# LayerNorm, turned rows and router logits of both mixtures, and the position biases, made inside the attention pipeline

### What does this kernel compute?

```
x = x + self-attention(LayerNorm(x))              # A0: 16 heads of 8 values, biases
x = x + cross-attention(LayerNorm(x), context)    # A1: 77 keys, biases
x = x + mixture 0(LayerNorm(x))                   # M0: 16 experts, each picks its 1024 best rows
                                                  #     by softmax of h @ gate_w.T; a shared expert for all
x = x + causal self-attention(LayerNorm(x))       # A2: rotary positions
x = x + cross-attention(LayerNorm(x), context)    # A3: 77 keys, a bias by relative position, from a table
x = x + mixture 1(LayerNorm(x))                   # M1: 8 experts, each row picks 2 of them, capacity 80
```

### Which lines change?

`front` and `relative_bias` are gone as blocks; attention takes a `Router` (weights, number of experts, tables, logits) and `lines`, and does their work at slots of its own:

- For the last 16 groups (A1's or A3's, t = 0 to 15): statistics on DVE in the group's slots 42 to 47, power, subtraction and multiplication of whole groups on POOL in slot 48, transposes on PE, one ACT copy and the store of the rows in slot 50, router products and their copy on DVE in slot 52. M1's output rows are stored group by group in slot 41. The pipeline ends 54 slots after the last group's start, before 41.
- The bias windows are loaded two to a slot from s = 22, cast by ACT at s = 50, and cast and subtracted by DVE in 18 pieces at s = 50 to 67.
- The tables of the choice are loaded at s = 24, with what was loaded there.
- V's products in A1 and A3 contract over 128 rows. So that the rows from 77 on add nothing, ACT first multiplies rows 64 to 127 of each of the three `v_ones` buffers with a 0/1 column `live`, once for each buffer and stage.

```diff
-    last = 8 * (ALL - 1) + X_AT + 2
+    last = 8 * (ALL - 1) + 54
 # SP
+                    if rel and s == 20:
+                        sp.wait_ge(line_copied, 1)
+                        sp.dma_start(lines, line[:]).then_inc(line_stored, 16)
+                    if rel and s >= 22:
+                        if s == 22:
+                            sp.wait_ge(line_stored, 16)
+                        for tile, src, landed in (w for w in (next(to_load, None), next(to_load, None)) if w):
+                            sp.dma_start(tile, src).then_inc(landed, 16)
...
+                    if router.out is not None and (t := routed_at(s, 41)) is not None:
+                        sp.wait_ge(x_done, ALL - NG + t + 1)
+                        sp.dma_start(router.out[t * GB * P:(t + 1) * GB * P].rearrange("(r p) d -> p r d", p=P), x_of(t)
+                                     ).then_inc(x_stored, 16)
+                    if (t := routed_at(s, 50)) is not None:
+                        sp.wait_ge(r_h_done, t + 1)
+                        rows = router.table[t * GB * P:(t + 1) * GB * P, 0:D].rearrange("(r p) d -> p r d", p=P)
+                        sp.dma_start(rows, r_h[:, t % 2]).then_inc(rows_stored[t % 2], 16)
 # POOL
+                    if (t := routed_at(s, 48)) is not None:
+                        par = t % 2
+                        pool.wait_ge(r_var_done, t + 1)
+                        nc.gpsimd.tensor_tensor(r_rstd[:, par], r_var_eps[:, par], c.minus_half[:], ALU.pow).then_inc(r_rstd_done, 1)
+                        if t >= 2:
+                            pool.wait_ge(r_hT_made, t - 1)
+                            pool.wait_ge(rows_stored[par], 16 * (t // 2))
+                        nc.gpsimd.tensor_tensor(r_h[:, par], x_of(t), wide(r_mean_var[:, par, :, 0:1]), ALU.subtract
+                                                ).then_inc(r_centred, 1)
+                        pool.wait_ge(r_centred, t + 1)
+                        pool.wait_ge(r_rstd_done, t + 1)
+                        nc.gpsimd.tensor_tensor(r_h[:, par], r_h[:, par], wide(r_rstd[:, par].rearrange("p (b d) -> p b d", d=1)),
+                                                ALU.mult).then_inc(r_h_done, 1)
 # ACT
+                    if (t := routed_at(s, 50)) is not None:
+                        act.wait_ge(r_hT_made, t + 1)
+                        if t >= 2:
+                            act.wait_ge(logits_made, t - 1)
+                        nc.scalar.activation(hT_of(t), ps_a[:], ACT.Copy).then_inc(r_hT_done, 1)
...
+                        if of(q).cross and nth_cross(q) <= 3:
+                            old = v_ones[64:P, q % 3].rearrange("p b h v -> p (b h v)")
+                            nc.scalar.activation(old, old, ACT.Copy, scale=of(q).w["live"][64:P, 0:1]).then_inc(cut_done, 1)
+                            act.wait_ge(cut_done, nth_cross(q))
 # DVE (statistics as in line 512 to 527, at slots 42 to 47)
+                if rel:
+                    for v in range(4):
+                        rows = slice(32 * v, 32 * v + 32)
+                        nc.vector.tensor_copy(rel.w["turn64"][rows, :], c.turn[rows, P - 32 - 32 * v:P - 32 * v]).then_inc(turn64_done, 1)
+                    dve.wait_ge(line_made, 2)
+                    nc.vector.tensor_copy(line[:], ps_a[0:H, 0:2 * span].rearrange("p (w n) -> p w n", w=2)).then_inc(line_copied, 1)
...
+                    if (t := routed_at(s, 52)) is not None:
+                        dve.wait_ge(logits_made, t + 1)
+                        nc.vector.tensor_copy(router.logits[:, GB * t:GB * t + GB, :],
+                                              ps_a[:, 0:GB * router.n_exp].rearrange("p (b e) -> p b e", b=GB)).then_inc(logits_done, 1)
...
+                    if rel and 50 <= s < 68:
+                        k = s - 50
+                        half, u = divmod(k % 6, 3)
+                        full, out = wideT[:, half, u].rearrange("p g n -> p (g n)"), rel.w["biasT"][:, half, u, :]
+                        if k < 6:
+                            if k == 0:
+                                dve.wait_ge(windowsT_in, 16 * 24)
+                            nc.vector.tensor_copy(out, full).then_inc(biasT_high, 1)
+                        else:
+                            low = slice(32, 64) if k < 12 else slice(96, P)
+                            dve.wait_ge(biasT_high, k % 6 + 1)
+                            nc.vector.tensor_tensor(out[low], full[low], out[low], ALU.subtract).then_inc(biasT_low, 1)
 # PE
-                                ins = mm(ps_o[32 * g:32 * g + VW, j * P:(j + 1) * P], v_ones[0:nk, q % 3, r, 4 * j + g, :],
-                                         probs[0:nk, n % 4, (4 * jj + g) * P:(4 * jj + g + 1) * P], start=True, stop=True)
+                                ins = mm(ps_o[32 * g:32 * g + VW, j * P:(j + 1) * P], v_ones[:, q % 3, r, 4 * j + g, :],
+                                         probs[:, n % 4, (4 * jj + g) * P:(4 * jj + g + 1) * P], start=True, stop=True)
...
+                    if (t := routed_at(s, 50)) is not None:
+                        q = ALL - NG + t
+                        pe.wait_ge(r_h_done, t + 1)
+                        if q + 5 < ALL:
+                            pe.wait_ge(q_copied, nth_plain(q + 5))
+                        else:
+                            pe.wait_ge(x_done, min(q + 2, ALL))
+                            pe.wait_ge(logits_done, t)
+                        for r in range(GB):
+                            ins = nc.tensor.transpose(ps_a[:, r * P:(r + 1) * P], r_h[:, t % 2, r, :], c.ident[:])
+                        ins.then_inc(r_hT_made, 1)
+                    if (t := routed_at(s, 52)) is not None:
+                        q = ALL - NG + t
+                        pe.wait_ge(r_hT_done, t + 1)
+                        if q + 5 < ALL:
+                            pe.wait_ge(k_copied, nth_plain(q + 5))
+                        for r in range(GB):
+                            ins = mm(ps_a[:, r * router.n_exp:(r + 1) * router.n_exp], hT_of(t)[:, r * P:(r + 1) * P],
+                                     router.weights[:], start=True, stop=True)
+                        ins.then_inc(logits_made, 1)
```

More of the change, by code:

```diff
@@ L70, in blk, with attention @@
     return ap[:, bass.ds(b, 1), :].rearrange("p b n -> p (b n)")
-def attention(nc, c, stages, ahead, *, x_dram, ctx_dram, scratch):
+def attention(nc, c, stages, ahead, *, x_dram, ctx_dram, scratch, lines, router):
     ALL = len(stages) * NG
@@ L179, in attention @@
         cleared = sem("cleared")
+        cut_done = sem("cut_done")
         masked_done = sem("masked_done")
@@ L540, in _ @@
                            ).then_inc(bo_made, 1)
+                if rel:
+                    for way in range(2):
+                        mm(ps_a[0:H, way * span:(way + 1) * span], rel.w["rel_bias"][:], rel.w["buckets"][:, way * span:(way + 1) * span],
+                           start=True, stop=True).then_inc(line_made, 1)
                 def ring_free(u):
@@ L740, in __init__ @@
         self.cross = nk == S_CTX
+class Router:
+    def __init__(self, weights, n_exp, table, logits, hT_all, out, extra):
+        self.weights, self.n_exp, self.table, self.logits = weights, n_exp, table, logits
+        self.hT_all, self.out, self.extra = hT_all, out, extra
 def load_constants(nc, a, dram, ahead):
@@ L1904, in expert_choice @@
                     hT_all = t.sb(f"{name}_hT_all", [P, NG, GB * P], F32)
-                    front(nc, c, name, w[name + "_front"], ahead, n_exp=N_EXP0, table=table0, logits=logits, hT_all=hT_all,
-                          acc=acc0, extra=0)
+                    with nc.cleanup_on_exit():
+                        before(Router(w[name + "_front"]["router"], N_EXP0, table0, logits, hT_all, None, 0), route_in)
                     softmax(nc, c, name, N_EXP0, logits)
@@ L1924, in token_choice @@
                     logits = Names(nc, early).sb(f"{name}_probs", [P, B, N_EXP1], F32)
-                    front(nc, c, name, w[name + "_front"], ahead, n_exp=N_EXP1, table=table1, logits=logits, hT_all=None,
-                          acc=out_rows, extra=EXTRA)
+                    with nc.cleanup_on_exit():
+                        before(Router(w[name + "_front"]["router"], N_EXP1, table1, logits, None, out_rows, EXTRA), route_in)
                     softmax(nc, c, name, N_EXP1, logits)
```

301 lines of the change are left out of this document (101 added, 200 removed).

### Where does the old version spend its time?

How to read it: one execution, slowest core, us unless ns; L and a number is a source line. 1 busy time by engine, 2 the same in 40 slices (tenths; PEclk the granted TensorE clock), 3 DMA queues, 4 the chain that set the end, 5 groups by cost and what they waited for, 6 DMA issues and landing times. The chain is left out here.

```text
span 2292.9 us, 71573 instructions
## 1 busy us (share of the span) xinstructions
PE 1776.5 (77%) x29614; PEld 1176.7 (51%) x29614; DVE 1340.9 (58%) x2806; ACT 1165.5 (51%) x1640; POOL 1167.5 (51%) x1049
## 2 busy tenths in 40 slices
PE   4888889999967937877777418999989999994544
PEld 2555556666656834544554204555555555553533
DVE  2777764555466776866655235777765444433762
ACT  2777775767623424544444104666766666641132
POOL 3455543444233617888888715777775333301124
PEclk9999995889757968989888756999999999975567
DMA  5444443444321112433343342333333333324222
GB/s 167 135 148 134 145 139 109 128 126 131 100 84 23 55 46 67 81 69 69 69 74 50 34 113 79 116 125 126 119 124 113 115 118 112 119 77 133 55 60 46
DMA packets 224975, 225.61 MB, mean 98 GB/s; under 512 B 61808, under 2 KB 171168, under 8 KB 224672
## 3 DMA queue, kind: packets, MB, share of 16 engines
q1 hardware_dynamic: 199328, 201.62, 29.2%
q0 software_dynamic: 25344, 19.62, 6.5%
HBM read 143.12 MB, written 78.42 MB: 97 GB/s over the span
## 5 line engine op out<-in xcount | busy, mean ns | idle before, releaser
L477 DVE TENSOR_REDUCE A_row_max<-A_ps_ring 128x8 bf16<-128x1024 f32 (+1 forms) x512 | 516.6, 1009 | 327.8 <-PE A_ps_ring L563 324.7
L378 ACT ACTIVATE A_probs<-A_ps_ring 128x1024 f32<-128x1024 f32 (+1 forms) x512 | 524.9, 1025 | 310.3 <-PE A_ps_ring L642 305.9
L660 PE MATMUL A_ps_o<-A_probs,A_v_ones 128*32 128x128 f32 (+1 forms) x8192 | 357.2, 296 | 16.7 <-POOL A_probs L365 15.4
L660 PEld LDWEIGHTS A_ps_o<-A_probs,A_v_ones 128*32 128x32 f32 (+1 forms) x8192 | 206.4, 115 | 79.4 <-POOL A_probs L365 18.0
L1493 POOL DMA_INDIRECT M_experts_rows<-table,M_experts_index x144 | 170.6, 1184 | 147.8 <-DMA M_experts_index<-list 105.3
L1507 POOL DMA_INDIRECT acc<-M_experts_res,M_experts_index x128 | 214.9, 1679 | 43.9 <-issue 43.6
L578 PE MATMUL A_ps_ring<-A_q_parts,A_k_parts 32*128 32x128 f16 x4096 | 217.3, 227 | 0.0
L642 PE MATMUL A_ps_ring<-A_max_rows,sel 32*128 32x128 bf16 x4096 | 214.0, 225 | 0.2 <-issue 0.2
L563 PE MATMUL A_ps_ring<-A_k_parts,A_q_parts 32*128 32x128 f16 (+1 forms) x4096 | 192.9, 214 | 22.8 <-ACT A_probs L378 20.0
L563 PEld LDWEIGHTS A_ps_ring<-A_k_parts,A_q_parts 32*128 32x128 f16 x4096 | 114.3, 96 | 155.6 <-issue 135.8
L1577 ACT ACTIVATE M_experts_act_g<-M_experts_ps_g 128x512 f32<-128x512 f32 x128 | 75.8, 594 | 190.2 <-PE M_experts_ps_u L1755 188.7
(11 more groups left out here) (228 smaller groups left out, 3944.1 us busy)
## 6 DMA issues: line engine op xcount, KB each, us to landing
A_q_parts<-parts_q SPq DMA_DIRECT2D x128, 256.0 KB, 3.2
parts_q<-A_q_both SPq DMA_DIRECT2D x64, 256.0 KB, 2.1
A_k_parts<-parts_k SPq DMA_DIRECT2D x64, 256.0 KB, 3.2
numerators<-A_raw SPq DMA_DIRECT2D x64, 256.0 KB
A_outT<-numerators SPq DMA_DIRECT2D x64, 256.0 KB, 3.2
A_outT<-reciprocals SPq DMA_DIRECT2D x64, 256.0 KB, 3.3
A_k_parts<-parts_k SPq DMA_DIRECT2D x64, 154.0 KB, 2.9
parts_k<-A_k_both SPq DMA_DIRECT2D x32, 256.0 KB, 3.3
```

The costliest lines, as they stand in the source:

```text
L378: nc.scalar.activation(probs[0:nk, n % 4, :], ring[0:nk, (2 * s) % 3].rearrange("p j n -> p (j n)"), ACT.Exp, scale=scale).then_inc(exp_do ...
L477: nc.vector.tensor_reduce(row_max[:, b % 2, 2 * half:2 * half + 2, 0:4], ring[:, (2 * s + 1) % 3, :, 0:4 * nk].rearrange("p j (g k) -> p j ...
L660: ins = mm(ps_o[32 * g:32 * g + VW, j * P:(j + 1) * P], v_ones[0:nk, q % 3, r, 4 * j + g, :], probs[0:nk, n % 4, (4 * jj + g) * P:(4 * jj ...
```

### What were the times without the change?

| | |
|---|---|
| time before | 2288.22 us, the median of 3 runs (2284.24 to 2310.7) |
| profiled execution | 2294.69 us, its span 2292.9 us, mean granted TensorE clock 0.849 |
| PE busy | 1776.5 us (77%), 29614 matmuls |
| DVE busy | 1340.9 us (58%) |
| POOL busy | 1167.5 us (51%) |
| ACT busy | 1165.5 us (51%) |
| DMA | 225.61 MB, 98 GB/s on average |

### What was expected?

PE was taken as full in A1 and A3, partly at a lowered clock. Gains of 149.5 us less costs of 29 took the profiled 2294.7 to 2174, so a median of 2168 us, range 2138 to 2215.

### What happened to the run time?

Faster: a run takes 4.0% less time than it did.

The changed kernel takes 2189.66 us (median of 4 runs, 2187.55 to 2193.05), the kernel before, on the same chip, 2286.23 (4 runs, 2277.18 to 2310.7): ratio 0.9601, 95% interval 0.9561 to 0.9640. The profiled execution took 2189.39 us with a span of 2187.7; against the profiled 2294.69 of before that is 105.3 us less. I forecast 2168 and a range of 2138 to 2215: faster, within the range, with a gain 22 us too large.

What follows compares the result with a forecast made beforehand.

Steps and rivals of the forecast that it cites:

- The fronts: Between the last x of A1 or A3 and the M0 or M1 softmax: gains of 37.8 and 52.8 us.
- The bias block: Ahead of A2: all 29.3 us leave this place, small casts and a copy stay; gain 27.9 us.
- The clock: 128-row V products hold A1 at full clock, gain 27 us; each attention's last two groups, 4 of at most 13.
- Work added to A1 and A3: Transposes, router products and POOL passes beside pairs: cost 9 us in A1 and 5 in A3.
- The scaling: ACT scales a 64 x 2048 V tile six times, 2.0 us each on PE's path: cost 12 us, bounds 0 and 14.
- The bias pieces: DVE's 8.5 us of bias work over 18 slots, partly hidden: cost 2 us, bounds 0 and 8.5.
- The tables' loads: On SP at s = 24, ahead of the next group's queries: cost 1 us in all, bounds 0 and 4 a stage.
- The clock that falls as before: Rival: A1's clock falls as before, the 27 and 4 us are missing: 2202 us; chance 0.25.
- A new wait at POOL or SP: Rival: SP waits in slot 50 behind POOL's rows, queries and keys late: 2206 us, or 2237 without clock gain; chance 0.08.
- my own sign: Prediction wrong in kind if PE waits for POOL or SP in slot 50 or at the loads of queries; no size.
- Everything hidden: Rival: router products and scaling cost nothing, clock stays up to both attentions' ends: 2130 to 2140 us; chance 0.08.
- The slower case: Rival: added slots and ACT's 2 us holes drop the clock in A1 and A3: up to 2440 us; chance 0.015.

Runs made afterwards that it cites:

- experiment 1: The kernel before with only V's products of A1 and A3 widened to 128 rows, V's added rows scaled to zero: 2268.82 us, ratio 0.9898.
- experiment 2: The changed kernel with V's products of A1 and A3 over 77 rows again and no scaling of the V buffers: 2216.63 us, ratio 0.9690.
- 3: The changed kernel with V over 128 rows but without ACT's six scalings of the V buffers: 2176.49 us, ratio 0.9483.
- Experiment 10: The changed kernel with DVE making the normalized rows in slot 50 instead of two POOL passes: 2275.09 us, ratio 0.9952 against the kernel before.
- number 7: The changed kernel with each scaling of a V buffer cut into four parts in four slots ahead of the V copy: 2178.46 us, ratio 0.9500.
- experiment 6: The changed kernel with the choice's tables loaded one every four slots from slot 60, not together at slot 24: 2189.35 us, ratio 0.9563.
- 9: The changed kernel with one of four transposes and router products per group t = 0 to 12 on PE: 2187.73 us, ratio 0.9522.
- 4: The changed kernel with the 18 DVE pieces of the bias tiles one every five slots, not one in each: 2184.54 us, ratio 0.9529.

### Why was the prediction right, and where it was not?

The fronts and the bias block, 118.5 of the 149.5 us of forecast gains, came as worked out. The clock's mechanism held in experiment 1. The total came closer than its terms: gains and costs were both too small, and the errors cancel in part.

**The fronts** (37.8 and 52.8 us): right. 39.3 less 1.2 of SP's waiting, and 52.6. The 16.8 us behind A1 were 16.4 in my working, those behind A3 16.3. The store of the rows did go out ahead of the reciprocals' store, and cost 1.2 us (626.43 against DVE's end at 625.21) where I had 1.9. Not in my working was the seam of the blocks, now 1 us longer at each softmax.

**The bias block** (27.9): right; 29.6 less the 1.9 us by which A2's first statistics come later (1284.96 to 1292.2, 7.2 us, before 5.3).

**The clock** (27 + 4): the mechanism held, the size was too small. Experiment 1 moves A1's clock by the rows alone, 0.82 to 0.98; experiment 2 moves the time and the clock of the whole span back, and 2 against 3 gives 40 us in the medians. In the traces, five of A1's groups before (17, 18, 21, 22 and 27) took 32.6 us more than five at 16.35, and in the change groups 19 to 29 are all at full clock; I had 33 and left 6 of them for short falls. I had taken the last groups at 4 of 13: A3's two went from 45.0 to 36.1 us alone, at a clock of 1.00, A1's from 33.8 to 31.3. That makes 44 us. Not all of it need be the rows: in the traced run of experiment 2 the added work kept most of A1 at full clock without them. By the Trainium skill ("TensorE: Matmul & The Clock Gate", Part 1) the clock follows how busy TensorE has lately been, and by that the wider rows would gain nothing. Experiment 1 does not agree: the rows alone brought 24.5 us. Experiment 10 agrees as far as it goes: behind a hole of 2.1 us the clock was lower. What these traces show is that both matter, holes and how many rows the products fill; why rows in which V holds zeros count as filled is open.

**Work added to A1 and A3** (9 and 5): A3 right, 0.36 us a group of PE's own work (13 x 0.36 = 4.7) against 0.4. In A1 the group went from 16.35 to 17.26, 0.9 instead of 0.7: 12 us. 0.7 of it is the added work (17.26 against experiment 1's 16.57), as forecast; the other 0.2 is the difference between experiment 1 and the kernel before, so it would be the wider V, which I had at nothing, but experiment 1's groups differ among themselves by more.

**The scaling** (12): 13 us, right in size and partly for another reason. I had six times 2.0 us of ACT on the path; number 7 shows that as much as 2.9 us of ACT a time is nearly free when it is cut up and spread, and the clock was lower for a while behind some of the holes.

**The bias pieces** (2, bounds 0 and 8.5): the step that failed. Measured are 12 us in groups 3 to 6. I divided DVE's free quarter by slots and took the pieces' lengths from the earlier trace rows, where DVE worked alone and in three instructions. In A2 POOL is busy for 76% of the time, and the same bytes took 18.2 us instead of 8.5 (6 casts 5.3, 12 subtractions 12.9). Cutting them up is 2 us of that: at their shortest the 18 pieces make 6 x 0.40 + 12 x 0.68 = 10.6. The other 7.6 us come beside POOL. So the upper bound was no bound: a length measured with the neighbour idle isn't one with the neighbour busy. By the Trainium skill ("GPSIMD Engine Reference", Key points) GpSimd shares its SBUF interfaces with VectorE, and contends with DVE instructions in a two-port mode or with two SBUF inputs. The trace agrees for the subtraction, which has two SBUF inputs, and for the row maximum from PSUM, which does not stretch. The cast, with one input, stretches as well; whether it ran in a two-port mode no trace shows. I had not weighed it.

**The tables' loads** (1, bounds 0 and 4 a stage): 5.3 us in A0's second group, past the upper bound there, but experiment 6 got no time back by moving them. Undersized as a local cost, open as a cost of the total.

With these sizes the sum is 38.1 + 52.6 + 27.7 + 40 - 12 - 5 - 13 - 12 - 5.3 = 111; M0 and M1 from the softmax on take back 1.7: 109.4, and 105.3 were measured. The 4 us between them are less than the 40 is known by.

**The rivals.** The clock that falls as before gave 2202 with the scaling in it; experiment 2, without the scaling, had 2216.6 in the median and is the nearest case, but its one trace does not have A1's long falls. A new wait at POOL or SP: present, but small (6.5 us in 189 of A1); the larger one appeared at DVE. By my own sign the prediction would be wrong in kind, since POOL and SP's transfers did appear as what PE waits for: 1.5 us for the rows of slot 50 in A1, and 2.9 us for the parts of k in A0 (the sign named queries). It named no size, and should have. Everything hidden: refuted by 9, 3 and 4. The slower case, holes that pull the clock down in both stages, didn't come from ACT's six holes, but number 10 shows that the mechanism is real. A hole of 2.15 us in every group of A1 costs 20.16 - 17.26 = 2.9 us a group and more where the clock stays low for longer; with A3's groups that is 79 of the 85 us.

### What carries over to other kernels?

Price an instruction that moves beside other work from a row in which its neighbour was busy, for DVE and POOL above all; here it took 18.2 us where 10.6 would have done, and was the cost that the forecast had too small by most, 10 us. When PE is the bound, look at each single hole and not at the sum of busy time: six pieces of 2 us on ACT cost 13 us, and the same work in four short parts each, longer in all, 2. And when PE is busy throughout and slow, look at how many rows of the array its products fill.

### What did the runs show of the hardware that was not expected?

- V products over 128 rows, 51 of them zeros in V, kept the clock at 0.98 in a stretch in which 77 rows had 0.82, with 16.6 us less of PE's busy time in 249.
- DVE casts of 128x512 took 0.40 to 1.51 us, subtractions of 32x512 0.68 to 1.66, and a tensor_scalar of 128x128 0.33 to 1.31, the long ones beside POOL instructions on SBUF. A piece of the bias tables that started while POOL was busy ended 0.28 us (cast) or 0.54 us (subtraction) after POOL's instruction; one that started first kept its own length.
- Leaving out three in four of the transposes and router products (number 9) gave 0.5 us a group of A1 and 2 us in the median, with a clock of 0.75 at the end of A1 in the execution looked at.
- The spread of the runs narrowed from 33.5 us (before) to 5.5 (after); with V over 77 rows it was 35.9, and in the kernel before with V over 128 rows 8.3.
